# An audio tower on one core: transposing transfers held back until reads of y have landed, two router pieces and two writes moved by a step or two

## The chip, the cores and the metric

One Trainium2 chip, one core. The time is device microseconds of one execution, as a median over runs; lower is better. A profile of one execution shows what each engine, each queue and each transfer did.

## The reference, cut to what matters

A signal of 16 rows by 4000 samples is interpolated, cut into 249 windows of 64 and turned into tokens (spectrum, mask, soft minimum). One attention block with sigmoid weights and one mixture of experts follow, each behind a layer norm and each added back.

```python
h = tokens(x)                                     # (16, 249, 64), mirror-symmetric in the last axis
xn = layernorm(h)
q, k, v = (xn @ Wq), (xn @ Wk), (xn @ Wv)          # 8 heads of 64
attn = sigmoid(einsum('bifh,bjfh->bijh', q, k) * 8.0)
h = h + relu(einsum('bijh,bjfh->bifh', attn, v) @ Wo)
x2 = layernorm(h)
gates = softmax(x2 @ gW + gb); top 2 of 4 experts
h = h + shared_mlp(x2) + sum over the top 2 of weight * expert_mlp(x2)
```

## The kernel before, in words

The 16 batch rows are worked in eight groups g = 0 to 7 of two rows (500 tokens each). The attention stage runs 64 steps n = 8g + t. At each step PE computes the scores of one unit (`scores(n)`, line L487, eight matmuls), ACT takes their sigmoid (`probs`, L1323), and PE mixes the values of the unit two steps back (`mix(n - 2)`, L505). Into these steps the order of PE, written out by hand, puts other work: transposes and projections of a later group (`x_transpose`, `y_project`), the output product of the group before (`attn_out`, L516), and from n = 48 on eight pieces of the first router (`gates`, L544), at the steps that `GATE_STEPS` names. A piece is two token tiles; pieces 2i and 2i + 1 read the normalised tokens of group i (`X2T[:, i]`).

The scores need y, the product of the tokens and the score weights, with another layout over the partitions. So y goes through device memory. For each group g and each half k of the heads, DVE writes y to `YP` in two parts, high and low (`y_cast`, then `y_rest`); the parts are sent to `y_stage` (`send`, L285 and L288), and read back as two copies into `YS` (`read_back`, L298 and L306). `stage_read` is the wait for the landing of such a read: the scores of group g wait at t = 0 for half 0 and at t = 4 for half 1.

Group 2's half 0 is sent from ACT's queue, one part behind step 6 and one behind step 7; group 1 has one part sent there behind step 3. All other sends and all reads are issued by SP, in one written order. For g = 3 to 7 SP does:

```python
send(g, 0); read_back(g - 1, 1); send(g, 1); read_back(g, 0)
if 4 <= g < NG - 1: x2_turn(g - 4)
```

and then `x2_turn(3)`, `read_back(7, 1)`, `x2_turn(4)`, `x2_turn(5)`, `x2_turn(6)`. Each of these first waits, on SP, for what it needs: `send` for DVE's low part, `read_back` for the landing of the `send` of the same half, `x2_turn` for `x2s_done`. A wait on SP holds all that is written behind it.

`x2_turn(g)` (L313) is a transposing transfer: it turns the normalised tokens of group g, laid down by POOL in `x2s` (two buffers, used in turn), into `X2T[:, g]`. POOL writes a buffer of `x2s` again only after the transfer that read it has landed (`x2_ready` in `norm2`), and the router's pieces and the experts' first layer (L620) wait for the landing too. Group 7 is turned by PE.

After the attention stage PE runs the experts group by group (L620, L636, L646, L679, L704, L728), and the results go out.

Of the kernel before, what the change touches and what calls it, by code (L numbers as in the profile page):

```python
# [37 lines left out]
NG = NB // 2  # L38
# [5 lines left out]
PARTS = ((0, 0, 2), (1, 0, 3), (0, 1, 4), (1, 1, 5), (2, None, 6), (3, None, 6))  # L44
EPS = 1e-5
BY_PE = (NG - 1,)
GATE_STEPS = tuple(8 * (NG - 2) + t for t in (0, 1, 2, 7, 8, 9, 12, 15))
EVEN = P // 16 * 16
STAGE = 512
OUT_BANK, LAST_BANK = 6, (7, 7, 3, 4)  # L50
# [64 lines left out]
def build(nc, x, cf_in, ch_in, wa_in, wf_in, out, y_dram):  # L115
    with ExitStack() as ctx:
# [141 lines left out]
        def stage_read(eng, g, k):  # L258

            eng.wait_ge(y_in[g % 3][k], 32 * len([n for n in range(g % 3, g + 1, 3) if n]))  # L260


        @block.sync
        def _(sp):
            for i, cols in enumerate(TAP_COLS):
                if i == 1:
                    sp.wait_ge(pad_set, 2)
                elif i == 2:
                    sp.wait_ge(pad_pool, 1)
                rows = TAPS if i else TAPS0  # L270
                sp.dma_start(tapsT[0:rows, cols], x[0:rows, cols]).then_inc(taps_in[i], 16)
            sp.wait_ge(taps_in[2], 16)
            sp.dma_start(wa[:], wa_in).then_inc(attn_w_in, 16)
            sp.dma_start(ch[:], ch_in).then_inc(const16_in, 16)
            sp.dma_start(wf[:], wf_in).then_inc(ffn_w_in, 16)


            def send(g, k):

                if g < 3:  # L280
                    for hl, ready in enumerate((y_hi, y_lo)):
                        if (g, k, hl) == (1, 1, 0):
                            continue
                        sp.wait_ge(ready, 2 * g + k - 1)
                        sp.dma_start(y_dram[g - 1][hl, k], YP[:, g % 2, hl, k, :]).then_inc(y_part_out[g - 1][k][hl], 16)  # L285
                    return
                sp.wait_ge(y_lo, 2 * g + k - 1)
                sp.dma_start(y_dram[g - 1][k, :, :, 0:TG].rearrange("h p n -> p h n"),  # L288
                             YP[:, g % 2, :, k, :]).then_inc(y_out[g % 2][k], 16)

            def read_back(g, k):

                if g < 3:
                    for hl in range(2):
                        sp.wait_ge(y_part_out[g - 1][k][hl], 16)
                        stage = y_dram[g - 1][hl, k]
                        src = bass.AP(stage.tensor, stage.offset, [[4 * TG, R], [0, 2], [1, 4 * TG]])
                        sp.dma_start(YS[F * hl:F * hl + F, g % 3, 4 * k:4 * k + 4, :].rearrange("p m n -> p (m n)"),  # L298
                                     src).then_inc(y_in[g % 3][k], 16)
                    return  # L300
                sp.wait_ge(y_out[g % 2][k], 16 * ((g - 1) // 2))
                sp.wait_ge(s_mm, 8 * (g - 3) + 4 * (k + 1))
                stage = y_dram[g - 1][k, 0]
                for copy in range(2):
                    src = bass.AP(stage.tensor, stage.offset, [[4 * STAGE, 2 * R], [STAGE, 4], [1, TG]])
                    sp.dma_start(YS[copy:128:2, g % 3, 4 * k:4 * k + 4, :], src).then_inc(y_in[g % 3][k], 16)  # L306

            def x2_turn(g):

                if g == 0:  # L310
                    sp.wait_ge(x2s_pad, 1)
                sp.wait_ge(x2s_done, g + 1)
                sp.dma_start_transpose(X2T[:, g], x2s[:, g % 2].rearrange("p t c -> p (t c)")).then_inc(x2t_in[g % 2], 16)  # L313

            for k in range(2):
                send(1, k)
                read_back(1, k)
            send(2, 1)
            read_back(2, 0)
            for g in range(3, NG):  # L320
                send(g, 0)
                read_back(g - 1, 1)
                send(g, 1)
                read_back(g, 0)
                if 4 <= g < NG - 1:
                    x2_turn(g - 4)
            x2_turn(3)
            read_back(NG - 1, 1)
            for g in range(4, NG - 1):
                x2_turn(g)  # L330
            for g in range(NG - 3):
                sp.wait_ge(res_done, g + 1)
                sp.dma_start(out[2 * g:2 * g + 2, 0:NW - 1, :].rearrange("b (p c) f -> p b (c f)", c=2),
                             res[0:P - 1, (g + 1) % 2].rearrange("p b c f -> p b (c f)")).then_inc(out_done[g % 2], 16)
                sp.dma_start(out[2 * g:2 * g + 2, NW - 1, :].rearrange("(a b) f -> a b f", a=1),
                             res[P - 1:P, (g + 1) % 2, :, 0, :]).then_inc(out_done[g % 2], 16)
            for g in (NG - 3, NG - 2):
                sp.wait_ge(res_done, g + 1)
                sp.dma_start(out[2 * g:2 * g + 2, 0:2 * EVEN, :].rearrange("b (p c) f -> p b (c f)", c=2),
                             res[0:EVEN, (g + 1) % 2].rearrange("p b c f -> p b (c f)")).then_inc(out_done[g % 2], 16)  # L340
            for b in range(2):
                sp.wait_ge(res_done, NG + 2 * b)
                sp.dma_start(out[NB - 2 + b, 0:2 * EVEN, :].rearrange("(p c) f -> p (c f)", c=2),
                             res[0:EVEN, 2, b].rearrange("p c f -> p (c f)")).then_inc(last_out, 16)
            sp.wait_ge(out_done[0], 32 * (NG // 2 - 1) + 16)
            sp.wait_ge(out_done[1], 32 * (NG // 2 - 2) + 16)
            sp.wait_ge(last_out, 4 * 16)
# [3 lines left out]
        def _(pe):  # L351
# [158 lines left out]
            def attn_out(g, tiles):  # L510
                pe.wait_ge(z_cp, 4 * g + 4)
                for t in tiles:
                    for half in range(2):
                        for c in range(4):
                            q0, q1 = R * c, min(R * c + R, P)
                            last = mm(ps[q0:q1, 7, t * F:(t + 1) * F], ZS[:, g % 2, half, t * P + q0:t * P + q1],  # L516
                                      outW[:, half, :], start=(half == 0), stop=(half == 1))
                last.then_inc(ao_mm, len(tiles))
# [11 lines left out]
            def gates(r, rows):  # L530

                bank = 6 + r
                if r == 0:
                    pe.wait_ge(w1_split, 5)
                    pe.wait_ge(y_lo, 2 * NG - 2)
                else:
                    pe.wait_ge(base_done, 1)
                for g in (5, 6, NG - 1) if r else (rows.start // 4,):
                    x2_ready(pe, g)
                for i in range(rows.start, rows.stop):  # L540
                    row, wide = NB * r + i, F if r else R
                    for q0 in range(0, P, wide):
                        q1 = min(q0 + wide, P)
                        last = mm(ps[q0:q1, bank, 2 * i * E:2 * (i + 1) * E],  # L544
                                  X2T[:, row // 4, row % 4, q0:q1],
                                  wg[:].rearrange("p k e -> p (k e)"), start=True, stop=True)
                last.then_inc(gate_mm, 1)
# [21 lines left out]
            for n in range(8 * NG):  # L569
# [23 lines left out]
                if g >= 1 and t in out_steps(g):  # L593
# [5 lines left out]
                    attn_out(g - 1, (tile,))  # L599
                if n in GATE_STEPS:  # L600
                    i = GATE_STEPS.index(n)
                    gates(0, slice(2 * i, 2 * i + 2))
# [196 lines left out]
        def _(dve):  # L799
# [184 lines left out]
            def gate_logits(r):  # L984

                dve.wait_ge(gate_mm, r + len(GATE_STEPS))
                gb = wf[0:P, slice(*WF["gb"])].unsqueeze(1).broadcast_to([P, NB, E])
# [259 lines left out]
        def _(act):  # L1247
# [71 lines left out]
            for n in range(8 * NG):  # L1319
                act.wait_ge(s_mm, n + 1)  # L1320
                if n >= 3:
                    act.wait_ge(z_mm, n - 2)
                fn(probs[:, n % 3].rearrange("p (j h) n -> p j (h n)", j=2), ps[0:P, 2 * (n % 2):2 * (n % 2) + 2, 0:TG],  # L1323
                   ACT.Sigmoid, scale=SCORE_SCALE).then_inc(s_act, 1)
                if n in (0, 2):
                    part_high(4 + n // 2)
                if n == 3:
                    act.wait_ge(y_hi, 2)
                    act.dma_start(y_dram[0][0, 1], YP[:, 1, 0, 1, :]).then_inc(y_part_out[0][1][0], 16)
                if n in (6, 7):  # L1330
                    hl = n - 6
                    act.wait_ge((y_hi, y_lo)[hl], 3)
                    act.dma_start(y_dram[1][hl, 0], YP[:, 0, hl, 0, :]).then_inc(y_part_out[1][0][hl], 16)
            gate_sigmoids(0)
# [218 lines left out]
```

## Time and profile before

| what | us |
|---|---|
| median of 2 runs | 155.47 (155.09 to 155.85) |
| the profiled execution, its own time | 156.58 |
| span of that execution, first to last instruction | 154.8 |

The profiled execution has 1.78 us outside its span. All times in the views below count from the start of the span. A row of the timeline gives start, length, engine, line, operation, operands, count, and in brackets how long the engine was idle before it and what ended that. "SPq" and "ACTq" rows are the issuing of transfers: their length is the time the queue of that engine took to issue, not that of the transfer. The time from issue to landing comes from the transfers' view.

### The profile page before, as it was taken

How to read it: one execution, taken by the hardware profiler on the slowest of the kernel's cores; microseconds unless marked ns; L12 is line 12 of the kernel's file. 1: busy time of each engine (PE TensorE's matmuls, PEld its weight loads, DVE VectorE, ACT ScalarE, POOL GpSimd, SP SyncE). 2: the span in 40 equal slices, each digit the busy share in tenths (PEclk: the TensorE clock that was granted, in tenths of full speed). 3: DMA queues.
4: the chain of work that ended last, by engine and by line, in shares of the span. 5: the costliest groups of instructions: out<-in, count | busy, mean ns of one | idle time of the engine just before them, and what ended most of it. 6: DMA issues, size and time to landing. Idle time of an engine off the chain costs nothing.

```text
span 154.8 us, 6751 instructions
## 1 busy us (share of the span) xinstructions
PE 144.0 (93%) x2876; PEld 94.1 (61%) x2876; DVE 110.3 (71%) x282; ACT 119.0 (77%) x163; POOL 55.6 (36%) x101
## 2 busy tenths in 40 slices
PE   7999595999999897999999999999999999999990
PEld 1478532445466565678888789753376566575680
DVE  2297998998886757469685344589849989769681
ACT  3498992886989688899999899878958676967630
POOL 5000007969499652824734706355500000000000
PEclk9999659999999999999999999999999999999999
DMA  4391000054869359873949950101000110100113
GB/s 110 80 271 78 4 0 0 33 167 138 229 195 302 96 192 163 223 218 91 291 126 240 184 121 4 34 4 34 4 6 0 37 37 5 34 16 21 39 34 69
DMA packets 16734, 15.22 MB, mean 98 GB/s; under 512 B 4792, under 2 KB 15836, under 8 KB 16640
## 3 DMA queue, kind: packets, MB, share of 16 engines
q1 hardware_dynamic: 15888, 14.16, 35.0%
q10 hardware_dynamic: 816, 0.62, 1.4%
q8 instruction: 23, 0.38, 1.1%
q14 instruction: 7, 0.06, 0.2%
HBM read 9.26 MB, written 4.60 MB: 90 GB/s over the span
## 4 chain that ended last, share of the span: by engine, by line
PE 75%; ACT 7%; DVE 7%; POOL 4%; issue 2%; DMA 2%; DVEq 0%; POOLq 0%
PE ps L487 17%; PE ps L505 16%; PE ps L620 9%; PE ps L636 9%; PE ps L516 5%; PE ps L679 4%; PE ps L646 3%; DMA area<-x_in 2%; PE ps L728 2%; PE ps L704 2%; ACT area L1258 2%; PE ps L446 2%; PE ps L478 1%; ACT square L1256 1%; ACT probs L1323 1%
## 5 line engine op out<-in xcount | busy, mean ns | idle before, releaser
L1323 ACT ACTIVATE probs<-ps 125x1000 f32<-125x1000 f32 x64 | 62.9, 1006 | 8.4 <-PE ps L487 3.9
L505 PE MATMUL ps<-probs,xn 124*32 124x250 f32 (+1 forms) x512 | 44.1, 375 | 0.3 <-ACT probs L1323 0.2
L487 PE MATMUL ps<-YS,XT 128*32 128x500 f16 x448 | 39.0, 375 | 1.5 <-issue 1.5
L505 PEld LDWEIGHTS ps<-probs,xn 124*32 124x32 f32 (+1 forms) x512 | 20.7, 109 | 9.3 <-issue 1.9
L1341 ACT ACTIVATE area<-ps,wf 128x500 f32<-128x500 f32 x32 | 21.1, 672 | 4.9 <-PE ps L620 4.9
L947 DVE COPY ZS<-ps 128x250 f32<-128x250 f32 x32 | 13.2, 414 | 15.5 <-PE ps L505 15.2
L487 PEld LDWEIGHTS ps<-YS,XT 128*32 128x32 f16 x448 | 13.8, 96 | 4.8 <-issue 2.3
L1355 ACT ACTIVATE area<-ps,wf 128x500 f32<-128x500 f32 x20 | 13.5, 677 | 4.1 <-PE ps L636 2.0
L636 PE MATMUL ps<-area,wf 128*64 128x500 f32 x64 | 16.3, 584 | 0.0
L516 PEld LDWEIGHTS ps<-outW,ZS 128*32 128x32 f32 (+1 forms) x512 | 14.2, 108 | 2.9 <-issue 0.4
L516 PE MATMUL ps<-outW,ZS 128*32 128x64 f32 (+1 forms) x512 | 15.1, 219 | 0.0
L928 DVE CAST YP<-ps 128x500 f16<-128x500 f32 x14 | 9.5, 678 | 6.1 <-PE ps L446 5.9
L620 PE MATMUL ps<-X2T,w1h 128*64 128x500 f16 x64 | 12.5, 379 | 0.0
L620 PE MATMUL ps<-X2T,w1l 128*64 128x500 f16 x64 | 12.4, 376 | 0.0
L935 DVE TENSOR_TENSOR YP<-ps,YP 128x500 f16<-128x500 f32 x14 | 9.5, 678 | 0.4
L1411 POOL TENSOR_TENSOR lnsq<-ln 125x256 f32<-125x256 f32 x8 | 4.9, 614 | 13.1 <-DVE ln L964 13.1
L1433 POOL TENSOR_TENSOR norm<-norm,half_neg 125x4 f32<-125x4 f32 x2 | 2.0, 1013 | 20.9 <-DVE norm L873 20.9
L1415 POOL TENSOR_TENSOR lnst<-lnst,half_neg 125x4 f32<-125x4 f32 x8 | 8.1, 1014 | 0.7
L357 PE MATMUL ps<-warm 128*128 128x512 f16 x18 | 7.1, 556 | 1.0 <-POOL warm L1384 1.0
L1173 DVE TENSOR_TENSOR mixed<-ps,gw 125x512 f32<-125x512 f32 x12 | 7.7, 682 | 0.0
L679 PEld LDWEIGHTS ps<-wf,area 64*64 64x64 f32 (+1 forms) x384 | 6.6, 133 | 0.7
L620 PEld LDWEIGHTS ps<-X2T,w1h 128*64 128x64 f16 x64 | 3.9, 110 | 4.9 <-issue 3.8
(167 smaller groups left out, 256.3 us busy)
## 6 DMA issues: line engine op xcount, KB each, us to landing
YS<-y_stage SPq DMA_DIRECT2D x28, 250.0 KB, 4.2
y_stage<-YP SPq DMA_DIRECT2D x10, 250.0 KB, 3.7
wf<-wf_in SPq DMA_DIRECT2D x1, 712.0 KB, 6.3
y_stage<-YP SPq DMA_DIRECT2D x5, 125.0 KB, 3.6
tower_out<-res SPq DMA_DIRECT2D x5, 124.0 KB
wa<-wa_in SPq DMA_DIRECT2D x1, 512.0 KB, 5.2
y_stage<-YP ACTq DMA_DIRECT2D x3, 125.0 KB, 3.9
ch<-ch_in SPq DMA_DIRECT2D x1, 288.0 KB, 5.2
```

The costliest lines, as they stand in the source:

```text
L487: last = mm(ps[k0:k1, 2 * (n % 2) + j, 0:TG].rearrange("p (h n) -> p h n", h=2), XT[:, g % 3, (2 * bb + cj) * P + k0:(2 * bb + cj) * P + k ...
L505: last = mm(ps[R * hh:R * hh + R, 4 + bb, half * TB:(half + 1) * TB], xn[0:keys, 4 * g + 2 * bb + cj, :], probs[0:keys, n % 3, hh, :], sta ...
L516: last = mm(ps[q0:q1, 7, t * F:(t + 1) * F], ZS[:, g % 2, half, t * P + q0:t * P + q1], outW[:, half, :], start=(half == 0), stop=(half == 1))
L620: last = mm(ps[F * c:F * c + F, n % 3, 0:TG].rearrange("p (t n) -> p t n", t=4), w[:, e * 128 + F * c:e * 128 + F * c + F], x2_cols(g), st ...
L636: last = mm(ps[F * j:F * j + F, 3 + k, 0:TG], wf[:, WF["w2"][0] + e * F:WF["w2"][0] + (e + 1) * F], H1[:, g % 2, e, :], start=True, stop=True)
L679: last = mm(ps[q0:q1, EXPERT_BANK + j, (2 * t + k) * F:(2 * t + k + 1) * F], H2[F * j:F * j + F, g % 2, k, t * P + q0:t * P + q1], wf[F * ...
L928: v.tensor_copy(YP[:, g % 2, 0, k, :], ps[:, y_bank(g, k), 0:TG]).then_inc(y_hi, 1)
L935: v.tensor_tensor(YP[:, g % 2, 1, k, :], ps[:, y_bank(g, k), 0:TG], YP[:, g % 2, 0, k, :], ALU.subtract).then_inc(y_lo, 1)
L947: v.tensor_copy(ZS[:, g % 2, half, bb * TB:(bb + 1) * TB], ps[:, 4 + bb, half * TB:(half + 1) * TB]).then_inc(z_cp, 1)
L1323: fn(probs[:, n % 3].rearrange("p (j h) n -> p j (h n)", j=2), ps[0:P, 2 * (n % 2):2 * (n % 2) + 2, 0:TG], ACT.Sigmoid, scale=SCORE_SCALE) ...
L1341: fn(H1[:, g % 2, e, :], ps[:, n % 3, 0:TG], ACT.Relu, bias=wf[:, WF["b1"][0] + e:WF["b1"][0] + e + 1]).then_inc(l1_act, 1)
L1355: fn(dst, src, ACT.Relu, bias=wf[:, WF["b2"][0] + k:WF["b2"][0] + k + 1]).then_inc(l2_act, 1)
```

## The change

Three things are changed. Each transposing transfer on SP gets a wait ahead of it: `x2_turn(0)`, `(1)`, `(2)` wait until the reads of y of groups 4, 5, 6 half 0, which SP has issued just before, have landed; `x2_turn(3)` to `(6)` wait until the read of group 7 half 1 has landed, and `x2_turn(3)` is moved behind the issue of that read. The pieces 6 and 7 of the first router, the two that need `X2T[:, 3]`, are done at t = 6 and 7 of the last group (n = 62 and 63); before, at t = 4 and 7 (n = 60 and 63). ACT's two sends of group 2's half 0 are issued behind steps 7 and 8 in place of 6 and 7.

```diff
-GATE_STEPS = tuple(8 * (NG - 2) + t for t in (0, 1, 2, 7, 8, 9, 12, 15))
+GATE_STEPS = tuple(8 * (NG - 2) + t for t in (0, 1, 2, 7, 8, 9, 14, 15))
...
-            def x2_turn(g):
+            def x2_turn(g, behind=None):
 
+                if behind:
+                    stage_read(sp, *behind)
                 if g == 0:
                     sp.wait_ge(x2s_pad, 1)
                 sp.wait_ge(x2s_done, g + 1)
...
                 if 4 <= g < NG - 1:
-                    x2_turn(g - 4)
-            x2_turn(3)
+                    x2_turn(g - 4, behind=(g, 0))
             read_back(NG - 1, 1)
-            for g in range(4, NG - 1):
-                x2_turn(g)
+            for g in range(3, NG - 1):
+                x2_turn(g, behind=(NG - 1, 1))
...
-                if n in (6, 7):
-                    hl = n - 6
+                if n in (7, 8):
+                    hl = n - 7
                     act.wait_ge((y_hi, y_lo)[hl], 3)
                     act.dma_start(y_dram[1][hl, 0], YP[:, 0, hl, 0, :]).then_inc(y_part_out[1][0][hl], 16)
```

## Rows read from the trace of the kernel before

**Rows 1.** The page: busy time of the engines, and the sigmoid's group.

```profile
PE 144.0 (93%) x2876; PEld 94.1 (61%) x2876; DVE 110.3 (71%) x282; ACT 119.0 (77%) x163; POOL 55.6 (36%) x101
...
L1323 ACT ACTIVATE probs<-ps 125x1000 f32<-125x1000 f32 x64 | 62.9, 1006 | 8.4 <-PE ps L487 3.9
```

**Rows 2.** The chain in order of time: start, length, what.

```profile
61.13 0.85 issue
```

**Rows 3.** Timeline of PE, 60.6 to 62.2.

```profile
60.70 0.43 PE L487 MATMUL ps<-YS,XT 128*32 128x500 f16 x4
61.98 0.40 PE L487 MATMUL ps<-YS,XT 128*32 128x500 f16 x4 [0.85 <-issue]
```

**Rows 4.** Instruction queue in 48:50, 52:54, 58:60: packets, MB, share of 16 engines.

```profile
q8 instruction: 1, 0.02, 3.6%
...
q8 instruction: 1, 0.02, 5.1%
...
q8 instruction: 1, 0.02, 7.0%
```

**Rows 5.** Timeline of SP: what it issues, groups 4 to 7.

```profile
56.52 0.63 SPq L306 DMA_DIRECT2D YS<-y_stage  x1
57.24 1.31 SPq L313 DMA_TRANSPOSE X2T<-x2s  x1
61.30 0.39 SPq L288 DMA_DIRECT2D y_stage<-YP  x1
...
66.45 1.28 SPq L313 DMA_TRANSPOSE X2T<-x2s  x1
71.00 0.38 SPq L288 DMA_DIRECT2D y_stage<-YP  x1
...
79.35 0.38 SPq L288 DMA_DIRECT2D y_stage<-YP  x1
80.41 0.63 SPq L306 DMA_DIRECT2D YS<-y_stage  x1
...
86.65 1.18 SPq L306 DMA_DIRECT2D YS<-y_stage  x2
```

**Rows 6.** Transfers issued at 56.52, 62.38, 72.1, 61.30, 71.00, 97.69: KB, us to landing.

```profile
YS<-y_stage SPq DMA_DIRECT2D x1, 250.0 KB, 6.3
...
YS<-y_stage SPq DMA_DIRECT2D x1, 250.0 KB, 4.7
...
YS<-y_stage SPq DMA_DIRECT2D x1, 250.0 KB, 4.2
...
y_stage<-YP SPq DMA_DIRECT2D x1, 250.0 KB, 3.6
...
y_stage<-YP SPq DMA_DIRECT2D x1, 250.0 KB, 2.5
...
X2T<-x2s SPq DMA_TRANSPOSE x1, 2.4
```

**Rows 7.** Timeline of PE around 87: the scores of step 52.

```profile
87.19 0.60 PE L487 MATMUL ps<-YS,XT 128*32 128x500 f16 x7
```

**Rows 8.** Timeline of ACT, steps 7 and 8 and the two sends.

```profile
37.62 0.33 ACTq L1333 DMA_DIRECT2D y_stage<-YP  x1
38.05 1.01 ACT L1323 ACTIVATE probs<-ps 125x1000 f32<-125x1000 f32 x1 [0.91 <-PE ps L505]
38.33 0.33 ACTq L1333 DMA_DIRECT2D y_stage<-YP  x1
38.96 2.79 ACT L1323 ACTIVATE probs<-ps 125x1000 f32<-125x1000 f32 x3
```

**Rows 9.** Timeline of PE's weight loads: the scores of step 12.

```profile
42.27 0.12 PEld L487 LDWEIGHTS ps<-YS,XT 128*32 128x32 f16 x8 [0.37 <-DMA YS<-y_stage]
```

**Rows 10.** Timeline of PE: a router piece and the scores behind it.

```profile
96.12 0.20 PE L544 MATMUL ps<-wg,X2T 128*32 128x8 f16 x6
96.18 0.38 PE L487 MATMUL ps<-YS,XT 128*32 128x500 f16 x3
```

## The prediction, made before the run

> **What bounds the kernel now.** I read the page first. PE is busy 93% of the span, ACT 77% [rows 1], so a microsecond that comes off PE's path comes off the time, and a transfer matters only where PE waits for it. Next I read the chain in order of time. It runs through PE almost everywhere; in the attention stage it holds a piece of 0.85 us called "issue", which is PE waiting for nothing that the profile names [rows 2]. The timeline of PE shows where: in the middle of the scores of one step, four matmuls done, four to come, and a gap between [rows 3]. No semaphore stands between these matmuls. What is left is the instruction stream itself. It comes by DMA in blocks, and the transfers' view has them as a queue of their own, q8. Read stretch by stretch, a block's share of 16 engines over 2 us gives the time its packet took: 3.6% x 16 x 2 = 1.15 us at 48, 1.63 us at 52, and 2.24 us at 58, just ahead of the gap [rows 4].
>
> What is special about 58? SP's timeline: it issues the second copy of the read of group 4 half 0 at 56.52, and the first transposing transfer right behind it at 57.24 [rows 5]. That read took 6.3 us to land; two second copies with no transposing transfer issued right behind them took 4.7 and 4.2; a transposing transfer with nothing around it lands in 2.4 [rows 6]. So the stretch in which the block came slowly is also that in which read and transposing transfer were in flight together. That is a coincidence in one place, and the forecast hangs on reading it as cause.
>
> **Part 1, the waits ahead of the transposing transfers: what they give.** With the wait, the first transposing transfer isn't in flight at 58. The block then takes what it took beside reads alone, 1.15 to 1.63 us instead of 2.24: PE gets it 0.61 to 1.09 us earlier, of an idle 0.85. Gain 0.61 to 0.85; I take 0.70. The bounds are wider: nothing, if the block is slow for another reason, or a loss of the same 0.85, if the transfer in its new place slows the next block instead.
>
> A rule speaks against this term. The Trainium skill, "Runtime: NRT & Kernel Launch", section "Instruction fetch mechanics", says that an engine refills its instructions in blocks of 16 KiB by a DMA queue of its own and that crossing a block is mostly hidden. The trace agrees on the block (one packet, 0.02 MB, [rows 4]) and disagrees on the hiding by 0.85 us [rows 2]. And the Trainium skill, "DMA: Bandwidth & Descriptors", section "Rules for kernel authors", says that a transpose next to ordinary DMAs needs nothing. By these two the term would be zero and the rest of the sum would stand: that is the second rival.
>
> **Part 1, what the waits cost.** SP executes in order. Behind the waiting `x2_turn` stand the send of the next group's half 0, the read of this group's half 1, the next send, the next read. Before, SP had time to spare in each round: it issued the transposing transfer straight after the read (57.24 to 58.55) and then waited for y, sending at 61.30. Now each round of SP is a closed chain: send half 0, wait for its landing, read it back, wait for that landing (new), issue the transposing transfer, send the next. Its terms:
> - the landing of the second copy of a read: 4.2 to 4.7 [rows 6], taken as 4.45 (the 6.3 is what the change does away with);
> - the issue of a transposing transfer with its wake-up: 1.31 + 0.05 the first time, 1.28 later [rows 5], taken as 1.30;
> - the landing of a send: 2.5 to 3.6 [rows 6], taken as 2.9, nearer to the lower, as no read of y half 0 is then in flight, but not equal to it, as the transposing transfer has only just been issued;
> - from that landing to the second copy's issue: 0.63, the length of one issue [rows 5].
>
> First round: 56.52 + 4.45 + 0.05 + 1.31 = 62.33, where before the send of group 5 began at 61.30. A round then takes 2.9 + 0.63 + 4.45 + 1.30 = 9.28 us. The sends of group 6 and 7 move to 71.61 (was 71.00) and 80.89 (was 79.35). Rounds of before, set by PE, took 9.70 and 8.35 [rows 5], so SP falls behind in the last. The second copy of the read of group 6 half 1 is issued 1.06 us behind the last of these sends (80.41 less 79.35), at 81.95, and lands at 86.40. The scores of step 52 need it, and began at 87.19 [rows 7]; with part 1's gain PE is there at 86.49. So it is covered, by 0.1 us. I put the cost at zero, and this is the thinnest cover in the sum. With the upper ends (4.7, 3.6) the round takes 10.23, the sends come at 62.58, 72.81, 83.04, and the read lands at 88.80: 2.31 us of waiting. With the lower ends it lands at 84.6 and costs nothing. What else hangs on SP has more room: the reads of group 7 are needed four steps later each, and PE would have waited before.
>
> The transposing transfers themselves land later, and who waits for them? POOL, before it writes the same buffer two groups on, a whole round away for the first three. The fourth, for group 3's tokens, now follows the read of group 7 half 1, issued at 86.65 before [rows 5]. With SP 1.54 us behind, that read's second copy goes out near 88.8 and lands near 93.3; issue and the lone landing of 2.4 bring `X2T[:, 3]` to about 95.7.
>
> **Part 2, the router pieces.** That is why piece 6 moves: it stood at 96.12 [rows 10], and two steps of at least 1.006 us [rows 1] on it stands at 97.5 even with the gain taken off. Cover 1.8 us; without it PE would wait there one for one. The eight matmuls are the same. A piece costs PE the 0.06 us between its start and that of the next scores [rows 10]. Where it stood, the step had no output product in it, and ACT's sigmoid sets a step's least time; at t = 6 there is an output product too, and PE sets it. So 0.06 us may come onto the path; bounds 0 and 0.06; taken 0.06.
>
> **Part 3, ACT's two sends.** ACT waited for y behind step 6, and the sigmoid of step 7 began after 0.91 us of idling, just behind that send [rows 8]. Moved by a step, that sigmoid can begin some 0.5 us earlier. But four steps on, the scores of step 12 stood waiting for the landing of a read [rows 9], of group 1's half 1, whose sends were made earlier and do not move. What is gained before 42.27 is lost there. Value zero; bounds: a gain of 0.37 if that read lands sooner for having less traffic beside it, and a loss of up to 0.63, the way the second send moves (from 38.33 to behind the sigmoid of step 8 at 38.96), if group 2's first read then comes late by all of it.
>
> **Sum.** -0.70 + 0.06 + 0 + 0 = -0.64 us on the profiled execution: 156.58 to 155.94. That execution lies 1.11 us above the median of the runs shown; I take the difference over to the median: 155.47 - 0.64 = 154.83.
>
> **The rivals.** (a) SP is late: the closed chain takes the place of the idle it used to have, and the scores of step 52 wait. The point where it decides is a landing after 87.13, where the wait has eaten 0.64 us; the round is then about 9.6 us, only 0.3 more than I took. For it: what I sum are middles of few rows. Against it: each transfer now has less beside it. With the upper ends the net is 2.31 - 0.64 = +1.67, at 157.1; a middling case gives +0.5, at 156.0. If the read also took 6.3, with the transposing transfer now just ahead of it, it would land at 90.4: +3.3, at 158.7.
>
> (b) The block's delay has nothing to do with the transposing transfer, or moves to the next block: term one is zero, the sum is +0.06, at 155.5. For it: 1.63 us at 52 with no transposing transfer anywhere, so reads alone slow a block too. The two sections of the Trainium skill named above would have the same outcome.
>
> (c) The waits do nothing, as the reads have landed anyway: excluded, as the read issued at 56.52 landed 5.6 us after the transposing transfer was issued [rows 5, 6].
>
> **How the numbers follow.** Forecast 0.45, own range 154.4 to 155.2 (from the whole 0.85 and a few tenths of part 3, to 0.3 of waiting at step 52). Rival (b) 0.26. Rival (a) 0.28, of it 0.05 above +3.1 us. Some 0.01 is left for a fall of over 2%. The measurement of this kernel can tell about 2%, 3.1 us, from no change; nearly all cases lie inside: faster 0.02, same 0.92, slower 0.06. The range runs from 154.2 to 156.9: it holds the forecast, (b), and (a) up to a landing some two microseconds late.
>
> **What would show it.** Right: no gap of half a microsecond in PE near 61, q8's block there under 1.7 us, SP's sends of groups 5, 6, 7 near 62.3, 71.6 and 80.9, the read of group 4 half 0 landing in under 5 us, PE not waiting at step 52. Wrong by (a): PE idle at step 52 until a landing of `YS`, sends more than 9.6 us apart. Wrong by (b): the gap still there, or a new one a block later. Part 3: step 12's scores still begin at 42.3.

## The result, and the profile after

The change makes the kernel slower, by 1.5% in the ratio below and 1.9% in the medians.

| | before | changed |
|---|---|---|
| median, us | 155.9 (155.09 to 157.55, 10 runs) | 158.84 (156.95 to 161.69, 11 runs) |
| profiled execution, us | 156.58 | 157.64 |
| its span, us | 154.8 | 155.8 |

The ratio of changed to before is 1.0149 (95% interval 1.0108 to 1.0189). It is taken over executions within 1.5% of each kernel's fastest; the changed kernel has many above that, so its medians lie further apart, at 1.019. The record lists a twelfth execution of the changed kernel, at 154.96 us, which is in neither figure; with it that median would be 158.6. Executions differ by 2.5 us in the one kernel and 4.7 us in the other, which is more than most terms of the prediction; a single profile shows a mechanism, not its usual size.

The profiled execution of the changed kernel is the second quickest of the eleven, so the usual loss is larger than the one in this trace. It shows the mechanism of rival (a), and shows it at the step that the rival named. First PE, around step 52 (before: [rows 7]):

```profile
84.03 0.44 PE L517 MATMUL ps<-outW,ZS 128*32 128x64 f32 x16
86.63 0.61 PE L488 MATMUL ps<-YS,XT 128*32 128x500 f16 x8 [2.17 <-DMA YS<-y_stage]
87.07 0.95 PE L506 MATMUL ps<-probs,xn 125*32 125x250 f32 x8
```

PE finished step 51's output product by 84.46, then stood idle 2.17 us until a read of y landed. The chain in order of time now leaves PE for DVE's work on y at 60.75, and runs through SP's queue from 61.57 to 86.58 (start, length, what):

```profile
60.75 0.69 DVE YP L929
...
61.57 3.59 DMA y_stage<-YP
...
65.74 4.03 DMA YS<-y_stage
...
69.78 1.48 SPq L315
...
71.31 2.69 DMA y_stage<-YP
...
74.58 4.97 DMA YS<-y_stage
...
79.56 1.44 SPq L315
...
82.32 4.27 DMA YS<-y_stage
```

That is the closed round, piece by piece: the send lands (3.59, of which SP's waits put 0.6 down to DVE, whose low part of y was not yet there), the read lands (4.03), the transposing transfer is issued (1.48), the next send. What SP waited for ahead of the transposing transfers, in total, count, longest (the fourth is the wait behind the read of group 7 half 1):

```profile
SPq L315 <- DMA YS<-y_stage: 14.2, 4, 4.2
```

And SP's timeline, sends of half 0 and transposing transfers (before: [rows 5]):

```profile
60.20 1.32 SPq L315 DMA_TRANSPOSE X2T<-x2s  x1
61.57 0.83 SPq L288 DMA_DIRECT2D y_stage<-YP  x1
...
69.78 1.48 SPq L315 DMA_TRANSPOSE X2T<-x2s  x1
71.31 0.58 SPq L288 DMA_DIRECT2D y_stage<-YP  x1
...
79.56 1.44 SPq L315 DMA_TRANSPOSE X2T<-x2s  x1
81.05 0.58 SPq L288 DMA_DIRECT2D y_stage<-YP  x1
```

The sends are 9.74 us apart, both times. PE's rounds of eight steps, free of gaps in this execution, take 8.35: the sigmoids of steps 24, 32, 40 and 48 begin at 56.06, 64.41, 72.80 and 81.14. So SP loses 1.4 us a round.

A second loss follows the first. The stretches view (length, busy time of each engine, PEclk, DMA share, GB/s) shows the granted clock of TensorE:

```profile
80.00:84.40 4.40, 4.40 (x130) 3.30 (x120) 2.54 (x7) 4.27 (x6) 1.89 (x4) 1.00 0.59 144
84.40:86.60 2.20, 0.06 (x5) 0.00 (x0) 0.31 (x1) 0.46 (x1) 1.96 (x4) 1.00 0.95 269
86.60:88.00 1.40, 1.37 (x24) 0.76 (x28) 0.00 (x0) 0.71 (x1) 0.00 (x0) 0.70 0.92 281
88.00:90.00 2.00, 2.00 (x41) 1.09 (x34) 0.00 (x0) 0.98 (x2) 0.00 (x0) 0.50 0.12 41
90.00:91.00 1.00, 1.00 (x32) 0.72 (x28) 0.42 (x1) 0.32 (x1) 0.00 (x0) 0.71 0.85 261
```

The column behind POOL's is the clock: 1.00 before the idle, 0.50 from 88 to 90, which is the lower of its two levels, 1.2 instead of 2.4 GHz. Before the change it was 1.00 in all these stretches. The sigmoids of steps 53 and 54 come 2.03 and 1.78 us behind the ones ahead of them, where a step of this kind takes 1.07: 1.67 us more, on top of the wait. The clock was 0.50 throughout from 87.2 to 90.5.

Counted by the start of step 63's sigmoid, 99.06 before and 100.08 after, this execution lost 1.02 us. By step 51 it was 2.56 ahead (83.86 against 86.42); from there to step 54 it lost 3.68. Step 52's sigmoid was still 0.54 ahead (87.29 against 87.83): in this execution the wait ate most of the lead, and the slower clock turned what was left into a loss. Where the 2.56 came from: no gap near 61 (1.04 us in the start of step 28's sigmoid), hardly any near 50 (0.87 in that of step 19, far ahead of the first transposing transfer), shorter steps 24 and 33 (0.26 and 0.25), and 0.16 by step 16.

### The profile page after: what moved, and what is told of

The parts are those of the page before. It is cut to its first block, busy times and chain, and to the rows that moved or that the text cites. A ratio compares the mean times of both kernels' runs of the same rounds, so it can differ in the third digit from the quotient of the medians.

```text
span 155.8 us, 6757 instructions
## 1 busy us (share of the span) xinstructions
PE 144.0 (92%) x2876; PEld 91.8 (59%) x2876; DVE 110.5 (71%) x282; ACT 119.0 (76%) x163; POOL 55.9 (36%) x101
## 4 chain that ended last, share of the span: by engine, by line
PE 62%; DMA 13%; DVE 11%; ACT 7%; SPq 3%; issue 2%; POOL 0%; DVEq 0%; POOLq 0%
PE ps L506 11%; PE ps L488 10%; PE ps L621 9%; PE ps L637 9%; DMA YS<-y_stage 9%; DMA y_stage<-YP 4%; PE ps L680 4%; PE ps L517 3%; PE ps L647 3%; SPq L315 2%; PE ps L729 2%; PE ps L705 2%; DVE YS L1066 2%; PE ps L358 2%; ACT area L1259 2%
## 5 line engine op out<-in xcount | busy, mean ns | idle before, releaser
L506 PE MATMUL ps<-probs,xn 124*32 124x250 f32 (+1 forms) x512 | 41.7, 382 | 0.6 <-issue 0.4
L488 PE MATMUL ps<-YS,XT 128*32 128x500 f16 x448 | 36.7, 380 | 2.2 <-DMA YS<-y_stage 2.2
L506 PEld LDWEIGHTS ps<-probs,xn 124*32 124x32 f32 (+1 forms) x512 | 19.0, 110 | 10.2 <-issue 1.9
L517 PEld LDWEIGHTS ps<-outW,ZS 128*32 128x32 f32 (+1 forms) x512 | 13.4, 113 | 4.1 <-issue 1.4
L488 PEld LDWEIGHTS ps<-YS,XT 128*32 128x32 f16 x448 | 12.5, 98 | 4.5 <-DMA YS<-y_stage 2.3
L517 PE MATMUL ps<-outW,ZS 128*32 128x64 f32 (+1 forms) x512 | 14.0, 225 | 0.0
L358 PE MATMUL ps<-warm 128*128 128x512 f16 x18 | 7.8, 600 | 1.0 <-POOL warm L1385 1.0
```

The source lines that it names most:

```text
L358: mm(ps[:, 0, :].rearrange("p (a n) -> p a n", a=4), warm[:], warm[:].unsqueeze(1).broadcast_to([128, 4, 128]), start=True, stop=True)
L488: last = mm(ps[k0:k1, 2 * (n % 2) + j, 0:TG].rearrange("p (h n) -> p h n", h=2), XT[:, g % 3, (2 * bb + cj) * P + k0:(2 * bb + cj) * P + k ...
L506: last = mm(ps[R * hh:R * hh + R, 4 + bb, half * TB:(half + 1) * TB], xn[0:keys, 4 * g + 2 * bb + cj, :], probs[0:keys, n % 3, hh, :], sta ...
```

## The experiments

Theory S: SP's closed rounds are longer than PE's; they make the reads of half 1 late at steps 36, 44 and 52, PE stands idle there, and sometimes its clock falls behind that. Rivals: A, the loss comes from ACT's sends; G, from the router pieces; T, from the transposing transfers themselves, late or beside reads. Medians are of all runs of a kernel, 12 or 13 of each, but six of waits only and six with filler; the ratio is to the kernel before on the same chip.

| kernel | median us | ratio to before (95%) |
|---|---|---|
| sends only | 156.05 | 0.9987 (0.9931 to 1.0044) |
| waits only | 159.0 | 1.0238 (1.0171 to 1.0305) |
| changed, third without wait | 157.75 | 1.0051 (0.9992 to 1.0111) |
| changed, with filler | 160.79 | 1.0301 (1.0213 to 1.039) |
| changed, first three without wait | 156.9 | 0.9954 (0.9876 to 1.0032) |
| changed, turn behind the next read | 155.44 | 0.9979 (0.9933 to 1.0025) |
| first wait only | 156.43 | 0.9967 (0.9906 to 1.0028) |
| router pieces only | 155.38 | 1.0014 (0.9958 to 1.0069) |
| four buffers (control) | 155.12 | 1.0026 (0.9964 to 1.0088) |
| four buffers, turns late | 155.5 | 1.0012 (0.9941 to 1.0083) |

The medians of before beside these runs were 154.99 (the last two), 155.82 and 155.9 (the rest).

**Sends only.** The kernel before with this alone:

```diff
-                if n in (6, 7):
-                    hl = n - 6
+                if n in (7, 8):
+                    hl = n - 7
```

> The kernel before with nothing changed but ACT's two sends, a step later. Theory S (SP's chain of send, landing, read, landing, transposing transfer makes the read of group 6 half 1 late, PE stands idle at step 52 and its clock halves after that): no loss here, ratio 0.99 to 1.003, as the idle of 0.55 us ahead of step 7's sigmoid goes and is mostly eaten at step 12, where the scores wait for a read until about 42. Rival A (the loss comes from the sends, by way of the reads of group 2): ratio 1.01 or more with PE waiting in group 2. To be seen too: whether the gap of 0.6 us near 50 is gone, which in the changed kernel it is although no transposing transfer is near.

No loss that the ratio shows: rival A is out. The sigmoid of step 7 came 1.35 us behind that of step 6 instead of 1.91, and PE gave all of it back at step 12 and more, waiting for a read: from step 6 to step 12 this execution took 7.90 us, that of before 6.79. PE's rows:

```profile
41.10 0.39 PE L446 MATMUL ps<-XT,scoreP 128*32 128x500 f16 x4
42.68 0.61 PE L487 MATMUL ps<-YS,XT 128*32 128x500 f16 x8 [1.19 <-DMA YS<-y_stage]
```

A gap near 50 was there again (0.68 us in the weight loads), so in this execution the moved sends did not take it away.

**Waits only.** The changed kernel with the sends and router pieces as before. It leaves the whole of `x2_turn`'s edit.

> The changed kernel with the sends and the router pieces put back: the waits and the moved fourth transposing transfer alone. Theory S: the whole loss stays, ratio 1.01 to 1.02 against before, PE idle about 2 us ahead of step 52 and then a few us at a granted clock of 0.5. Rival A (sends) or G (router pieces in the last two steps): ratio 0.99 to 1.00.

The whole loss is here. In the profiled execution PE waits for reads twice, at steps 36 and 52:

```profile
69.72 0.61 PE L488 MATMUL ps<-YS,XT 128*32 128x500 f16 x8 [1.22 <-DMA YS<-y_stage]
...
88.53 0.61 PE L488 MATMUL ps<-YS,XT 128*32 128x500 f16 x8 [2.19 <-DMA YS<-y_stage]
```

The clock stayed at 1.00 behind both, although the second idle is as long as the one in the changed kernel (the figure behind POOL's, as above):

```profile
88.00:90.00 2.00, 1.47 (x40) 0.91 (x44) 0.00 (x0) 0.81 (x1) 0.50 (x1) 1.00 0.95 298
```

This execution went from 0.66 us ahead of before at step 51 to 1.36 behind at step 52 (89.19 against 87.83), by waiting alone. So the fall of the clock is not needed for the loss, and not each such idle brings it.

**The third without its wait.**

```diff
-                    x2_turn(g - 4, behind=(g, 0))
+                    x2_turn(g - 4, behind=(g, 0) if g < 6 else None)
```

> The changed kernel, but the third transposing transfer (issued in the round of group 6) goes out without its wait. Theory S: SP sends y of group 7 half 0 as soon as it is there, near 78 instead of 81, the read of group 6 half 1 lands 2 to 3 us sooner, PE doesn't wait at step 52, the clock stays at 1.0, and the kernel is 1.5 to 4 us faster than the changed one and 1 to 2.5 us faster than before (ratio 0.985 to 0.995). Rival T (a transposing transfer beside a read slows reads and instruction blocks, and more so in the third round): no faster than the changed kernel, with gaps in PE after 76.

Better than the changed kernel by 1.1 us in the median, not better than before. Theory S expected more, since it put the loss at step 52 alone. With two closed rounds left, the read of half 1 was late one round earlier, at step 44:

```profile
79.06 1.02 PE L488 MATMUL ps<-YS,XT 128*32 128x500 f16 x8 [2.83 <-DMA YS<-y_stage]
```

Step 52 had no wait (1.07 us). From 79 to 81 the clock was 0.50, as in the changed kernel:

```profile
79.00:81.00 2.00, 1.94 (x20) 0.82 (x24) 0.00 (x0) 0.87 (x1) 1.06 (x2) 0.50 1.26 221
```

**Filler ahead of step 52.** The changed kernel with matmuls on zeros; they are extra work and leave the outputs alone.

```diff
+                if n == 52:
+                    pe.wait_ge(s_act, n - 1)
+                    keep_warm(10)
                 if g >= 1 and cj == 0 and bb == 0:
                     stage_read(pe, g, half)
```

> The changed kernel with ten matmuls on zeros, 128x512, put into PE ahead of the wait of step 52 (about 2.1 us of work into a score bank that is overwritten behind it). They add work and leave the outputs as they are. If a part of the loss is the clock that falls after PE stood idle: the wait itself stays (the read lands at the same time), the granted clock stays at 1.0 from 86 to 91, steps 53 and 54 take 1.1 us instead of 2.0 and 1.8, and the kernel is 1.0 to 1.7 us faster than the changed one. If only the wait costs: same time as the changed kernel, within 0.3 us, or slower.

The time missed what was expected: 2 us slower than the changed kernel. The stretch around step 52 did not. The read that step 52 needs, issued at 86.35, landed at 90.4, and the filler covered the wait for it almost to the end:

```profile
88.25 2.33 PE L358 MATMUL ps<-warm 128*128 128x512 f16 x10
90.51 0.61 PE L491 MATMUL ps<-YS,XT 128*32 128x500 f16 x8
```

The granted clock stayed at 1.00 from 88 to 94, and steps 53 and 54 took 1.08 and 1.07 us. From step 48's sigmoid to step 55's this execution took 9.38 us, that of the changed kernel 11.03. But it was 3.9 us behind the changed kernel at step 48 already, ahead of the filler, by longer steps at 19, 24 and 36 and a wait of 1.78 us at step 44. Why these six executions are slower as a whole was not found, so the kernel's time does not tell what the clock is worth; that stays open.

**The first three without waits.**

```diff
-                    x2_turn(g - 4, behind=(g, 0))
+                    x2_turn(g - 4)
```

> The changed kernel with the waits of the first three transposing transfers taken away; those of the last four, behind the read of group 7 half 1, stay, and so do the sends and the router pieces. Theory S: SP sends each group's half 0 as soon as y is there, PE waits for no read at steps 36, 44 or 52, and the time is that of before or a little less: ratio 0.99 to 1.002. Rival T (the fourth transposing transfer landing late, or the last waits, cost the time): ratio 1.01 or more, with PE waiting for X2T at steps 62 and 63.

The loss is gone by the ratio; the median is 1.1 us above before, so the time alone is not conclusive. In the trace no step of groups 4 to 7 waits for a read, and steps 62 and 63 do not wait for `X2T`. That speaks against rival T's first form, that the last four waits and the late fourth transfer cost the time; the next kernel, which keeps them all, puts it out. The gaps of PE are back in this execution, near 51 and 62 (1.05 and 1.07 us, "issue").

**Turn behind the next read.** All waits stay; each of the first three transposing transfers stands one place later in SP's order.

```diff
                 read_back(g - 1, 1)
+                if g >= 5:
+                    x2_turn(g - 5, behind=(g - 1, 0))
                 send(g, 1)
                 read_back(g, 0)
-                if 4 <= g < NG - 1:
-                    x2_turn(g - 4, behind=(g, 0))
```

> All waits kept, but each of the first three transposing transfers is issued one place later in SP's order: behind the next group's send of half 0 and the read of half 1, so that the read it waits for has had a send and a read's issue more to land. Theory S (the chain is what costs, not the wait as such): SP hardly waits there, the sends of groups 5 to 7 follow y, PE waits for no read, ratio 0.985 to 1.00, below the changed kernel by 2 us or more. Rival T (a late or undisturbed transposing transfer is what costs): the same loss as the changed kernel.

This settles where the loss comes from. The same waits on the same semaphores, the same transfers, and the median falls from 158.84 to 155.44. What now stands behind each of the first three waits is the next send of half 1, no longer that of half 0 with the read of half 1. The sends of half 0 go out as soon as DVE has done y (SP's rows), and no step of groups 4 to 7 waits for a read:

```profile
60.27 0.36 SPq L288 DMA_DIRECT2D y_stage<-YP  x1
...
71.39 0.37 SPq L288 DMA_DIRECT2D y_stage<-YP  x1
...
79.73 0.37 SPq L288 DMA_DIRECT2D y_stage<-YP  x1
```

At L315 SP is listed as waiting only once, behind the last read (total, count, longest):

```profile
SPq L315 <- DMA YS<-y_stage: 2.5, 1, 2.5
```

Against before it is the same within the interval.

This kernel also speaks on the gap near 61. Its first transposing transfer is issued at 62.03, and PE had the gap a microsecond earlier, again in the middle of a step's scores:

```profile
59.67 0.42 PE L488 MATMUL ps<-YS,XT 128*32 128x500 f16 x4
61.00 0.40 PE L488 MATMUL ps<-YS,XT 128*32 128x500 f16 x4 [0.91 <-issue]
```

**First wait only.** The kernel before with `x2_turn(0, behind=(4, 0))` and no other wait.

> The kernel before with one wait alone, that of the first transposing transfer. It tells what the waits give apart from what three rounds of them cost. Theory S: one round's delay of 1 to 2 us at the send of group 5 leaves the read of group 4 half 1 about in time for step 36; the instruction block near 58 takes about 1.0 us; the gap near 61, if the transposing transfer makes it, is gone: ratio 0.993 to 1.003. If a single wait already makes step 36 or 44 wait: 1.005 to 1.01.

One closed round cost 2.15 us of waiting at step 36 in the profiled execution, and nothing that the ratio shows:

```profile
70.32 0.61 PE L489 MATMUL ps<-YS,XT 128*32 128x500 f16 x8 [2.15 <-DMA YS<-y_stage]
```

Here too the clock stayed at 1.00. The wait took what the missing gaps had given: step 35's sigmoid came 2.44 us ahead of before (67.56 against 70.00), step 36's 0.09. There was no gap near 61, but the last kernels show that this proves little.

**Router pieces only.** The kernel before with `(0, 1, 2, 7, 8, 9, 14, 15)`.

> The kernel before with only the router pieces moved, piece 6 from the fifth to the seventh step of the last group. Theory S: nothing that can be measured, 0 to 0.1 us, ratio 0.997 to 1.004. Rival G (the pieces cost the time): ratio above 1.01, with steps 62 and 63 longer by a microsecond or more.

Rival G is out. Steps 62 and 63 took 1.03 and 1.12 us; before 1.07 and 1.07.

**Four buffers, and turns late.** The control has four buffers of `x2s` instead of two, one landing semaphore for each transfer, and the pieces at `(6, 7, 8, 9, 11, 12, 14, 15)`. The second kernel adds:

```diff
-                if 4 <= g < NG - 1:
-                    x2_turn(g - 4)
-            x2_turn(3)
+            for g in range(4):
+                x2_turn(g)
```

> A control for the next kernel: the kernel before with four buffers for the normalised tokens instead of two, a landing semaphore for each transposing transfer, and the router pieces at t = 6 of group 6's last steps on (n = 54 to 63); the transposing transfers stay where they are, without waits. Expected by both theories: the time of before, ratio 0.995 to 1.005. It shows again whether PE has a gap near 61 with a transposing transfer issued right behind a read near 57.

> As the control, but the first three transposing transfers are issued only behind the read of group 7 half 0, near 83, so that from 57 to 83 none is in flight, and SP has no wait added. Theory of the gap (a transposing transfer beside a read holds up PE's instruction block, which the forecast took for 0.7 us): gaps of PE between 50 and 83 are gone, 0.6 to 1.5 us faster than the control. Rival (the gaps of PE come from when the block's packet starts, whatever transfers there are): gaps of the same kind and size are there in some executions, no difference beyond 0.5 us.

Both have the time of before. The control had gaps at 51 and 62 (0.69 and 1.33). In the second kernel no transposing transfer is in flight before 83, and PE has gaps of the same kind (PE timeline):

```profile
51.27 0.60 PE L486 MATMUL ps<-YS,XT 128*32 128x500 f16 x6 [1.55 <-issue]
...
57.32 0.41 PE L504 MATMUL ps<-probs,xn 124*32 124x250 f32 x3 [0.95 <-issue]
```

So no transposing transfer is needed for them. That rests on the trace: the equal time alone would not show it, as this order has a cost of its own. Its four transposing transfers in a row took SP's queue from 83.48 to 91.24 (the profile puts 1.1 us of that down to a wait for POOL), and the read behind them made PE wait 1.03 us at step 60:

```profile
83.48 7.76 SPq L313 DMA_TRANSPOSE X2T<-x2s  x4
91.34 1.20 SPq L306 DMA_DIRECT2D YS<-y_stage  x2
```

```profile
96.85 0.61 PE L486 MATMUL ps<-YS,XT 128*32 128x500 f16 x8 [1.03 <-DMA YS<-y_stage]
```

## Why the prediction was wrong

It forecast 154.8, 0.6 below before, and gave its range up to 156.9; the median came at 158.84. What happened was rival (a), given 0.28, at more than its middling price. Four of the five signs of being right were there: no gap near 61, a block of 0.96 us, sends near the forecast times, and a read of group 4 half 0 that landed in 4.8 us. The fifth, PE not waiting at step 52, was not, and the forecast hung on it. That (a)'s highest price, 158.7, lies beside the median is chance: it was worked out from a read of 6.3 us, and the read took 4.27.

**The first term, 0.70 us for the gap near 61: a cause that does not hold.** The prediction took the nearness of a slow instruction block and a transposing transfer as cause. It compared the read of 6.3 us that had a transposing transfer right behind it with two that had none; three more second copies in the same trace have one right behind, issued at 65.78, 74.36 and 82.52, and they landed in 5.0, 4.1 and 5.5 us. In the changed kernel the block took 3.0% x 16 x 2 = 0.96 us and the gap was gone, as forecast:

```profile
q8 instruction: 1, 0.02, 3.0%
```

But the gap is also there with no transposing transfer in flight (turn behind the next read; turns late has others like it), and it is absent with one issued right behind the read (sends only and router pieces only, where step 28's sigmoid came after 1.12 and 1.18 us instead of 2.12). Those two blocks, near 57 and 58, took 5.2% and 4.8%, 1.66 and 1.54 us, and the block of turn behind the next read 0.96 with the gap behind it. In sends only a block near 47 took 2.3 us, ten microseconds ahead of the first transposing transfer.

What the gaps go with is the moment at which the block is there. In the twelve traces PE has 19 "issue" gaps of over 0.3 us between 40 and 100, and each ends 1.27 to 1.56 us behind the end of an instruction block's packet: before the change the packet near 58 ended at 60.49 and PE went on at 61.98; in turn behind the next read a packet of 0.96 us ended at 59.55 and PE went on at 61.00. A slow packet is one way for a block to be late, a late start is another, and what decides the start was not found. Nor do these runs show that the waits leave the gaps alone: in the five traces with the first wait right behind its read, step 28 has no gap, but it has none in three of the seven others either.

The Trainium skill, "DMA: Bandwidth & Descriptors", section "Rules for kernel authors", says that a transpose next to ordinary DMAs needs nothing, in a row on transposes from different queues that corrupt each other's data. The last pair of kernels shows no difference in time either, at 1.0026 and 1.0012. By "Runtime: NRT & Kernel Launch", section "Instruction fetch mechanics", the Trainium skill has the crossing of a block mostly hidden: many are, but gaps up to 1.55 us are in these traces.

**The closed round: right in mechanism and nearly in size.** Sends were forecast at 62.33, 71.61 and 80.89; they came at 61.57, 71.31 and 81.05; the first of these still had to wait for DVE. The read was to land at 86.40 and landed at 86.6. The round took 9.74 instead of 9.28, past the 9.64 at which rival (a) begins to cost (0.36 above the forecast's round, not 0.3): issuing a transposing transfer took 1.48 and 1.44 where 1.30 was taken, reads 4.03, 4.97 and 4.27 against 4.45, sends 3.59 (with the 0.6 for DVE) and 2.69 against 2.9.

**The cover at step 52, and with it the waits' cost of zero: the step that failed.** "With part 1's gain PE is there at 86.49. So it is covered, by 0.1 us." The read landed 0.18 us later than that sum has it, but PE was there at 84.46, 2.03 us sooner, and stood idle for 2.17. The arrival came from one execution, with two gaps and a few long steps in it, of which only 0.70 was taken off. The prediction's own rows held the warning: SP's round of 9.28, and still 8.63 with its lower ends, stood against PE's gap-free 8.35 of the last round, and a queue that is slower than its consumer falls further behind with each round. So what PE gained ahead of these rounds came back as waiting. The first wait comes at step 36 in waits only, at 44 in third without wait and filler, at 52 in the changed kernel; the prediction costed step 52 alone.

**The price of waiting.** It was taken as one for one. In the changed kernel and in that with the third wait taken away, the clock halved behind the idle, at 1.67 us in the changed one; in two others it didn't, behind idles of 2.19 and 2.15. The sum had no such term, and in the profiled execution of the changed kernel it is what made the loss; in that of waits only the waits alone did.

**Parts 2 and 3: the values right, one marker off.** The router pieces cost nothing that can be measured (1.0014, interval 0.9958 to 1.0069), and `X2T[:, 3]`, issued at 92.46 and landed 2.6 us later, was there for steps 62 and 63. A step can be shorter than the 1.006 us that the prediction took as its least: before the change the sigmoids of steps 56 to 58 begin 0.90 apart; here it changes nothing, as the two steps in question took 1.98. ACT's sends are worth nothing that the ratio shows (0.9987, interval 0.9931 to 1.0044). The marker was that step 12's scores still begin at 42.3; in the changed kernel they began without a wait, and from step 6 to step 12 it took 6.53 us instead of 6.79:

```profile
41.70 0.25 PEld L488 LDWEIGHTS ps<-YS,XT 128*32 128x32 f16 x8
```

In sends only, they waited until 42.68, 7.90 us for the same steps. The bound of 0.37 for an earlier landing covers the one; the loss of 1.11 in the other is beyond the bound of 0.63. It need not come from the sends: with them unmoved, router pieces only took 7.70.

## What to carry to other kernels

When a wait is put into an in-order queue that also feeds the bound engine, add up the whole round that it closes and set it against the shortest round of that engine, with all its stalls taken off; if it is longer, gains upstream can come back as waiting, as they did here. The remedy here was order, not fewer waits: the same transfer with the same wait, one place further back in the queue, waited for a read that had landed by then (the third of them just so, 81.47 against an issue at 81.49). A gap that stands beside a transfer in one profile is a guess until a kernel without that transfer has been seen to lose the gap.

## What the runs showed of the hardware

- Idles of TensorE of about equal length had different ends: behind 2.17 us the granted clock fell, and was 0.50 from 87.2 to 90.5; behind 2.19 and 2.15 it stayed at 1.00. Behind 2.83 it fell.
- TensorE's instruction blocks, 0.02 MB each, took 0.9 to 2.3 us in these executions, and PE stood in the middle of a step's work for up to 1.55 us with no semaphore to wait for, with or without transposing transfers in flight. Each of these stops of over 0.3 us between 40 and 100 ended 1.27 to 1.56 us behind the end of a block's packet.
- The issue of one transposing transfer held SP's queue for 1.2 to 2.7 us in these executions; four in a row took 7.76, of which the profile puts 1.1 down to a wait for POOL.
